# A decoder stage rewritten in another order without hardware loops, a cross attention with two norms exchanged, and the first expert's weights loaded into attention buffers

## The edit

In the decoder both hardware loops become Python loops, so that every body is straight-line code, and the order of work inside a body is rewritten on all engines: on TensorE the transposes of the norm (`T1`) come after the output transposes (`OS`, `OT`), and the last row scores of the next group (`row_scores(n + 1, 1, 2)`) after the fourth tile of the hidden layer, not after the second; GpSimd adds the two bias rows (`add_row`) ahead of the eight `hidden_low` and no longer between them. In the cross attention VectorE scales the last norm before the norm of the sum. The first expert's weights are loaded, while the cross attention ends, into the buffers of the probabilities, and their halves are written into those of queries and keys by two operations each of ScalarE and VectorE at the head of the last cross body, instead of at the start of the experts' block.

```diff
--- before.py
+++ after.py
@@ -262,10 +262,10 @@
 
         a, f, b, t = ((lambda *x, on=on: [(stage, k) for stage, *ks in x for k in ks] if on else [])
                       for on in (ahead, front, back, tail))
-        out = f(("V", 0, 1)) + b(("OS", 0)) + a(("T1", 0)) + b(("OS", 1, 2)) + a(("T1", 1)) + b(("OS", 3))
-        out += t(("Y", 0)) + b(("OT", 0, 1)) + a(("QK", 0)) + f(("MT", 2)) + a(("QK", 1)) + b(("OP", 0, 1))
-        out += a(("QK", 2)) + t(("Y", 1)) + f(("MT", 3)) + t(("Y", 2)) + b(("T2", 0)) + a(("QK", 3)) + b(("T2", 1))
-        out += t(("Y", 3)) + a(("MT", 0)) + b(("H", 0, 1, 2, 3, 4, 5, 6, 7)) + a(("MT", 1))
+        out = f(("V", 0)) + b(("OS", 0, 1, 2, 3)) + f(("V", 1)) + b(("OT", 0)) + a(("T1", 0)) + b(("OT", 1))
+        out += t(("Y", 0)) + a(("T1", 1)) + b(("OP", 0)) + f(("MT", 2)) + b(("OP", 1)) + a(("QK", 0, 1, 2))
+        out += t(("Y", 1)) + f(("MT", 3)) + t(("Y", 2)) + b(("T2", 0, 1)) + a(("QK", 3)) + t(("Y", 3))
+        out += b(("H", 0, 1, 2, 3)) + a(("MT", 0)) + b(("H", 4, 5, 6, 7)) + a(("MT", 1))
         return out + [None] * (-len(out) % R)
 
     PRE, HEAD, SECOND = tiles_of(True, False, False, False), tiles_of(True, True, False, False), \
@@ -306,17 +306,15 @@
         run(PRE, -1, NG - 1, 1, 0)
         run(HEAD, 0, 0, 2, 0)
         run(SECOND, 1, 1, 3, 0)
-        with eng.Fori(0, L - 1) as l:
-            with eng.Fori(2, NG - 2) as g:
+        for l in range(L - 1):
+            for g in range(2, NG - 1):
                 run(STEADY, l * NG + g, g, 0, None)
-            run(STEADY, l * NG + NG - 2, NG - 2, 0, None)
             run(STEADY, l * NG + NG - 1, NG - 1, 1, l + 1)
             run(STEADY, l * NG + NG, 0, 2, l + 1)
             run(STEADY, l * NG + NG + 1, 1, 3, l + 1)
         n = (L - 1) * NG
-        with eng.Fori(2, NG - 2) as g:
+        for g in range(2, NG - 1):
             run(STEADY, n + g, g, 0, None)
-        run(STEADY, n + NG - 2, NG - 2, 0, None)
         run(LAST, n + NG - 1, NG - 1, 0, None)
         run(TAIL, n + NG, 0, 0, None)
         run(END, n + NG + 1, 1, 0, None)
...
@@ -570,62 +568,63 @@
                 key_scores(n, 0, 0)
                 row_scores(n, 2, 0)
                 values(kind, n, 0)
+            if back:
+                turn_outputs(kind, n, 0)
+                turn_outputs(kind, n, 1)
+            if front:
+                key_scores(n, 0, 1)
+            if back:
+                turn_outputs(kind, n, 2)
+                turn_outputs(kind, n, 3)
+            if front:
+                row_scores(n, 2, 1)
                 values(kind, n, 1)
             if back:
-                turn_outputs(kind, n, 0)
+                pe.wait_ge(on_in.sem, on_in.after(n - 1))
+                turn(kind, n, "OT", 0, OT_ps, On)
             if ahead:
                 pe.wait_ge(z1.sem, z1.after(n + 1))
                 turn(kind, n, "T1", 0, T1_ps, z[0])
             if front:
-                row_scores(n, 2, 1)
-                key_scores(n, 0, 1)
-            if back:
-                turn_outputs(kind, n, 1)
-                turn_outputs(kind, n, 2)
-            if ahead:
-                turn(kind, n, "T1", 1, T1_ps, z[0])
-            if front:
+                key_scores(n, 0, 2)
                 row_scores(n, 2, 2)
-                key_scores(n, 0, 2)
-            if back:
-                turn_outputs(kind, n, 3)
+            if back:
+                turn(kind, n, "OT", 1, OT_ps, On)
             if tail:
                 shrunk(kind, n, 0)
-            if back:
-                pe.wait_ge(on_in.sem, on_in.after(n - 1))
-                turn(kind, n, "OT", 0, OT_ps, On)
             if front:
                 row_scores(n, 3, 0)
                 key_scores(n, 1, 0)
-            if back:
-                turn(kind, n, "OT", 1, OT_ps, On)
+            if ahead:
+                turn(kind, n, "T1", 1, T1_ps, z[0])
+            if back:
+                if swap == 3:
+                    part_ready("o", l)
+                attended(kind, n, 0)
+            if front:
+                turn_maxima(kind, n, n, 2)
+                attend(n, 0)
+                key_scores(n, 1, 1)
+                row_scores(n, 3, 1)
+            if back:
+                attended(kind, n, 1)
             if ahead:
                 if swap == 1:
                     part_ready("qkv", l)
                 queries_keys(kind, n, 0)
-            if front:
...
@@ -634,41 +633,40 @@
             if ahead:
                 row_scores(n + 1, 0, 0)
             if front:
-                key_scores(n, 2, 1)
...
-                row_scores(n + 1, 0, 2)
-            if front:
-                key_scores(n, 3, 0)
-            if back:
-                turn(kind, n, "T2", 1, T2_ps, z[1])
             if tail:
                 shrunk(kind, n, 3)
             if front:
                 key_scores(n, 3, 1)
             if ahead:
-                row_scores(n + 1, 1, 0)
+                row_scores(n + 1, 0, 2)
             if front:
                 attend(n, 2)
                 key_scores(n, 3, 2)
             if ahead:
-                row_scores(n + 1, 1, 1)
-                turn_maxima(kind, n, n + 1, 0)
+                row_scores(n + 1, 1, 0)
             if back:
                 if swap == 3:
                     part_ready("f1", l)
                 hidden(kind, n, 0)
                 hidden(kind, n, 1)
             if ahead:
-                row_scores(n + 1, 1, 2)
+                row_scores(n + 1, 1, 1)
             if back:
                 hidden(kind, n, 2)
                 hidden(kind, n, 3)
+            if ahead:
+                row_scores(n + 1, 1, 2)
+                turn_maxima(kind, n, n + 1, 0)
+            if back:
                 hidden(kind, n, 4)
                 hidden(kind, n, 5)
                 hidden(kind, n, 6)
...
                 weights(l, "f2")
             if back:
                 gelu(kind, n, 0)
-            if ahead:
-                max_row(kind, n + 1, 0)
-            if back:
-                gelu(kind, n, 1)
                 gelu_high(kind, n, 0)
                 gelu_high(kind, n, 1)
+                gelu(kind, n, 1)
+                gelu(kind, n, 2)
                 gelu_high(kind, n, 2)
-                gelu(kind, n, 2)
                 gelu_high(kind, n, 3)
                 gelu(kind, n, 3)
+            if ahead:
+                max_row(kind, n + 1, 0)
+            if back:
                 gelu(kind, n, 4)
...
@@ -1006,61 +996,64 @@
                 query_bias(l)
             if front:
                 maxima(n, 2, 0)
-            if swap == 1:
-                weights(l, "qkv")
             if back:
                 outputs(kind, n, 0)
-            if front:
-                maxima(n, 2, 1)
-            if back:
                 outputs(kind, n, 1)
                 outputs(kind, n, 2)
                 outputs(kind, n, 3)
-            if ahead:
...
@@ -1106,30 +1099,30 @@
         def body(kind, n, g, swap, l, ahead, front, back, tail):
             if swap == 2:
                 pool.wait_ge(row_in[0].sem, row_in[0].after(l))
+            if front:
+                values(n, 0)
+                values(n, 1)
             if ahead:
                 query_key_low(n + 1, 0)
                 query_key_low(n + 1, 1)
-            if front:
-                values(n, 0)
-                values(n, 1)
-            if ahead:
                 query_key_low(n + 1, 2)
-                query_key_low(n + 1, 3)
-            if back:
-                hidden_low(n, 0)
-                hidden_low(n, 1)
+            if back:
                 if swap == 3:
                     pool.wait_ge(row_in[2].sem, row_in[2].after(l))
                 pool.wait_ge(z2.sem, z2.after(n - 1))
                 add_row(group(g, -1), 2, xb2)
-                hidden_low(n, 2)
-                hidden_low(n, 3)
             if front:
                 if swap == 2:
                     pool.wait_ge(row_in[1].sem, row_in[1].after(l))
                 pool.wait_ge(z1.sem, z1.after(n))
                 add_row(g, 1, xb1)
-            if back:
+            if ahead:
+                query_key_low(n + 1, 3)
+            if back:
+                hidden_low(n, 0)
+                hidden_low(n, 1)
...
@@ -1298,7 +1292,15 @@
         sp.dma_start(ctx32[:, :, :], dram["ctx"][:, :, 0:GB * S]).then_inc(ctx_in.sem, 16)
         sp.dma_start(w_raw[:, :], dram["cross_weights"]).then_inc(s_w_in, 16)
 
+        def first_expert(i):
+            sp.wait_ge(O_ps.sem, O_ps.after(NG - 1, C - 1 + i))
+            sp.dma_start(expert_raw(shared, i), dram["expert_weights"][0, :, i * KD * F:(i + 1) * KD * F])\
+              .then_inc(s_e_raw[i], 16)
+
         for n in BODIES:
...
@@ -1630,7 +1632,15 @@
             act.wait_ge(route.sem, route.after(n, TT + 2))
             act.activation(power[:, :, :], less[:, :, :], ACT.Exp).then_inc(powers.sem, 1)
 
+        def first_expert(i):
+            act.wait_ge(O_ps.sem, O_ps.after(NG - 1))
+            act.wait_ge(s_e_raw[i], 16)
```

(222 more changed lines are left out.)

17 lines of the change are left out of this document (4 added, 13 removed).

## What the kernel has to compute

```python
def layer(x):                                  # 4 of them: D = 256, 16 heads of 16, F = 1024
    xn = layer_norm(x, ln1_w, ln1_b)
    x = x + mha(xn, causal_mask + alibi)       # softmax(q @ k.T / 4 + mask) @ v, then @ Wo.T + bo
    xn = layer_norm(x, ln2_w, ln2_b)
    return x + gelu(xn @ ffn1.T + b1) @ ffn2.T + b2

def reference(x, ctx, ...):                    # x: 16 x 256 x 256, ctx: 16 x 120 x 192
    x = layernorm(x + final_norm(four_layers(x)))
    x = layernorm(x + cross_attention(x, ctx))           # 16 heads, then relu network 256-512-256
    logits = x @ Wr + br                       # 8 experts, softmax over the top two, all experts computed
    return layernorm(x + sum_e weight_e * (gelu(x @ W1_e + b1_e) @ W2_e + b2_e))
```

## Baseline

| | |
|---|---|
| median of 3 executions | 3777.93 us (3769.64 to 3788.14) |
| profiled execution | 3773.66 us, span 3771.8 us |
| mean granted TensorE clock | 0.963 of full |
| busy: PE, DVE, ACT, POOL | 3436.3 (91%), 2322.1 (62%), 1912.1 (51%), 1446.3 us (38%) |
| instructions | 97610 |

### One profiled run, no edit

The page is one execution under the profiler, slowest core; times in us unless marked ns, Lnnn a source line. Parts: engine busy times, 40 slices in busy tenths (PEclk is TensorE's granted clock), DMA queues, the critical chain, the costliest instruction groups (busy, mean ns, idle before and its releaser), DMA issues. The chain is left out here.

```text
span 3771.8 us, 97610 instructions
## 1 busy us (share of the span) xinstructions
PE 3436.3 (91%) x37088; PEld 2367.8 (63%) x37088; DVE 2322.1 (62%) x4708; ACT 1912.1 (51%) x2769; POOL 1446.3 (38%) x1340
## 2 busy tenths in 40 slices
PE   5889998989989899989994889699999999999998
PEld 3566666666666666666663555466666666666666
DVE  5777777777776777777734788544344343434356
ACT  4666767667666667676662667223222222323222
POOL 1233333333332323333433543244444444444443
PEclk8999999999999999999997899899999999999999
DMA  3100111101110001101001121300000000000000
GB/s 115 39 28 28 39 49 32 36 22 33 50 43 28 28 27 50 45 25 36 23 15 55 59 67 45 129 0 23 0 23 11 12 23 0 23 0 12 0 17 28
DMA packets 103915, 124.49 MB, mean 33 GB/s; under 512 B 17665, under 2 KB 94209, under 8 KB 101121
## 3 DMA queue, kind: packets, MB, share of 16 engines
q1 hardware_dynamic: 103520, 118.78, 9.5%
HBM read 50.13 MB, written 8.39 MB: 16 GB/s over the span
## 5 line engine op out<-in xcount | busy, mean ns | idle before, releaser
L2240 POOL TENSOR_TENSOR e_hT<-e_h,e_hT 128x512 f16<-128x512 f32 x512 | 591.5, 1157 | 780.7 <-DVE e_hT L2206 780.7
L75 PE MATMUL bank<-e_half,e_hT 128*128 128x256 f16 x6144 | 712.1, 273 | 1.5 <-POOL e_hT L2240 1.4
L991 DVE TENSOR_REDUCE mx<-maxima_pair 128x4 f16<-128x1024 f32 (+1 forms) x384 | 470.1, 1224 | 377.0 <-PE maxima_pair L482 375.3
L75 PEld LDWEIGHTS bank<-e_half,e_hT 128*128 128x128 f16 x6144 | 599.9, 98 | 126.4 <-issue 2.3
L2206 DVE CAST e_hT<-e_h 128x512 f16<-128x512 f32 x512 | 299.0, 587 | 454.1 <-ACT e_h L2164 454.1
L75 PE MATMUL bank<-xT,w_half 128*128 128x512 f16 x2304 | 536.0, 383 | 29.1 <-ACT mrow L770 18.3
L1091 POOL TENSOR_TENSOR QK<-qk,QK 128x512 f16<-128x512 f32 x128 | 148.2, 1158 | 1026.2 <-ACT QK L721 984.7
L789 ACT ACTIVATE PR<-scores_pair 128x1024 f32<-128x1024 f32 x384 | 393.4, 1024 | 177.4 <-PE scores_pair L499 97.8
L2164 ACT ACTIVATE e_h<-scores_pair,e_b 128x512 f32<-128x512 f32 x256 | 176.1, 688 | 493.7 <-PE scores_pair L75 444.5
L2164 ACT ACTIVATE e_h<-maxima_pair,e_b 128x512 f32<-128x512 f32 x256 | 175.9, 687 | 459.6 <-PE maxima_pair L75 445.8
L1098 POOL TENSOR_TENSOR hT<-h,hT 128x512 f16<-128x512 f32 x256 | 291.8, 1167 | 295.9 <-ACT hT L776 295.9
(11 more groups left out here) (166 smaller groups left out, 5620.1 us busy)
## 6 DMA issues: line engine op xcount, KB each, us to landing
QS<-QK SPq DMA_DIRECT2D x240, 128.0 KB, 2.1
KS<-QK SPq DMA_DIRECT2D x192, 128.0 KB, 2.1
e_raw<-in_expert_weights SPq DMA_DIRECT2D x16, 1024.0 KB, 5.0
w_raw<-in_weights SPq DMA_DIRECT2D x48, 256.0 KB, 3.1
c_x<-in_x SPq DMA_DIRECT2D x8, 512.0 KB, 4.0
xT_halves<-c_xT SPq DMA_DIRECT2D x16, 256.0 KB, 2.7
out<-e_z SPq DMA_DIRECT2D x8, 512.0 KB, 2.9
x<-in_x SPq DMA_DIRECT2D x1, 3584.0 KB, 15.4
```

The source lines that it names most:

```text
L75: last = pe.matmul(out, stat(a, k), mov(b, k), start=(k == 0 and n == 0), stop=(k == tiles - 1 and n == 2))
L991: dve.tensor_reduce(out, src, AX.X, ALU.max, negate=True).then_inc(mx_in.sem, 1)
L2240: pool.tensor_tensor(low, h32[:, m % 2, :], hT[odd][0][:, m, :], ALU.subtract)\
```

## Forecast, written ahead of the run

TensorE, 91% busy, was taken as the bound; its idle time was to fall by 72 us (decoder), 8 (cross attention) and 5 (experts), 85 us, less some 5 for unseen waits: 80 us, to 3698 us, range 3650 to 3755.

## On the chip

The edit saved 3.6% of the run time.

The changed kernel takes 3642.55 us (3637.52 to 3642.92) against 3775.26 us, a ratio of 0.9644 with a 95% interval of 0.9627 to 0.9661. It was forecast faster, at 3698 us with a range down to 3650: the direction was right, the size was not, a gain of 133 us against a forecast 80.

The account below looks back on a forecast made before the run.

Parts of the forecast that it names:

- The new order gives two thirds of 81 us of waits back, about 55 us: Decoder: of the 44.7 us of first-norm waits and the 36 us beside them, two thirds come back, about 55 us.
- the 36 us that unrolling was to add to them: Decoder: 14 unrolled bodies would wait for the first norm too, about 2.6 us each.
- the 3 to 4 us that were forecast: Decoder: with the bias additions out of GpSimd's stretch, the norm was to end 3 to 4 us sooner.
- 72 us: Decoder total: 17 us from unrolling alone plus 55 us of waits given back by the new order.
- Unrolling alone saves 17 us: Decoder loops: straight-line code removes 53.4 us of stalls, but 14 bodies then wait 2.6 us each, leaving 17 us.
- TensorE has other work before the norm's transposes: Decoder: row scores starting the norm come two hidden tiles (2.6 us) later, but TensorE has other work before the transposes.
- The rival, that the later row scores start the norm too late in every body, 3844 us: Decoder: 32 bodies lose 2.6 us more and gain only the 17 us, ending at 3844 us; chance of slower 0.07.
- Cross attention 8 us: Cross attention: last norm comes one scaling sooner, about 2 us undisturbed, in some five of seven waits, about 8 us.
- experts 5 us: Experts' start: most of the 15.3 us wait goes, less VectorE's two splits ahead of the last router; net 5 us.
- a loss that was forecast: Experts: VectorE's two splits, 2.28 us each, now stand ahead of the last group's router.

## Afterwards

### Why the prediction was wrong

**The main cause.** Of the 133 us, about 88 come from one move on an engine that is 38% busy: GpSimd adds two bias rows ahead of its work on the low halves of the hidden layer (the second of the two float16 halves of each number) instead of in the middle of it. With the old kernel's loops written out, that move alone took the time from 3735.3 to 3647.1 us; undone in the changed kernel alone, it took 3642.6 to 3813.7 us. Before, GpSimd ran 14.5 us without a gap while VectorE computed the next group's first norm, a chain of a dozen tiny operations, and each of these took 0.65 to 1.1 us, until the GpSimd instruction beside it ended, where 0.16 is its undisturbed time. TensorE waited for that norm at a body's head, or hid the wait behind a loop's jump. The written-out loops give another 38 us, measured by themselves, and the cross attention and the experts' weights together some 3.5 us, less than can be told from nothing.

**The new order gives two thirds of 81 us of waits back, about 55 us: the waits were sized right, and TensorE's clock behind them was priced at nothing.** This is the step that failed. The 81 us are the waits for the first norm, 44.7 us, and the 36 us that unrolling was to add to them. The old kernel with its loops written out and GpSimd's order changed, set against the same kernel with only the loops written out, shows what failed: the norm took 11.2 us in place of 15.0, about the 3 to 4 us that were forecast, and TensorE's idle time in the decoder fell by 53.8 us. But its busy time fell as well, by 33.1 us for the same matmuls, and the sum had no term for that: it priced a wait by its length alone. In the changed kernel, behind a wait of 2.27 us, twelve matmuls took 4.45 us that took 2.76 ahead of it, at a granted clock of 0.59; behind one of 1.07 us the clock stayed at 1.00. Over the decoder of the whole change TensorE's busy time fell by 33.2 us, beside 93.7 us of idle time; 72 us had been forecast for both.

**Unrolling alone saves 17 us: too small, 38 us.** The trade was right: 53.4 us of stalls behind jumps went, and the waits for the norm rose from 44.7 to 81.8 us, 37 us of it back. What the sum left out stood in the same list of waits: 25 waits of about 0.7 us among the hidden layer's matmuls (18.3 us), and short ones for the norm's transposed copy (5.2 us, 1.6 left). All but that vanished with the loops. With the 33 us above, these some 21 us make up the difference between the 127 us of the decoder and the 72 forecast.

**TensorE has other work before the norm's transposes: worth nothing beside GpSimd's move.** With TensorE, ScalarE and VectorE in the old order, and only GpSimd's changed, the decoder ended at 1896.9 us, in the changed kernel at 1899.9.

**The rival, that the later row scores start the norm too late in every body, 3844 us: a loss of that kind is real.** With the bias additions back between the low halves, the new order took 3813.7 us, 78 us more than the old order with the additions in that same place and no loops (3735.3). The later start of the norm fits that, but no run moved the row scores alone. The loss did not come to pass because the norm, 15.7 us before, takes 9.5.

**Cross attention 8 us, experts 5 us: some 3.5 us together.** In the cross attention one scaling less ahead of the last norm was worth 1.3 us in four of its seven waits, not some 2 us in five (four such scalings take 1.38 us where GpSimd doesn't disturb them), and the waits for the maxima grew by 3.5 us, two of them, of 1.2 us each, right behind the norm's: it seems that what was moved forward moved other operations back. At the experts' start most of the 15.3 us was to go, but 8.9 us are left, because the load of the experts' input ended only then; and the two splits of 2.28 us ahead of the last router made a wait of 5.1 us where 1.5 stood, a loss that was forecast. That leaves 2.8 us of the 5.

Left open: which of the new order's other moves help and which hurt, since together they come to nothing beside GpSimd's; what GpSimd's move gives with the loops kept, which no run tried; and what inside a looped body made the 0.7 us waits. They also stay out of the new order with its loops kept.

### What to carry to other kernels

Look for tiny dependent operations that take several times their usual time: another engine's work beside them is a cause to test early, however little that engine is used, and moving 5.5 us of such work to an idle stretch cost nothing here. Price a wait on TensorE with the matmuls behind it: where the granted clock behind it is low, removing the wait can be worth more than its length, here 33 us beside 54 us of idle time. And before a large reordering is credited, run its smallest part alone.

### What was not expected of the hardware

At each jump back to a loop's head TensorE stood still for 3.1 to 4.4 us (14 times, 53.4 us), and part of that hid a wait for the norm, while straight-line code, at fewer instructions (92882 against 97610), showed one such stall of 1.0 us in the decoder. The Trainium skill, "Runtime: NRT & Kernel Launch", section "Instruction fetch mechanics", says that a taken branch out of the fetched pages stalls until the target's page is loaded; the stalls agree with that, though no run here shows the loading itself.

How VectorE loses time beside GpSimd is uneven: reductions from PSUM and the statistics keep their time (1.22 and 1.4 us in either kernel), while a 128x4 step takes 0.16 us alone, and one that starts while a GpSimd instruction runs lasts until that ends. While GpSimd ran without a gap, one step ended with each of its instructions, so that a step took 0.65 us beside additions of 0.70 us and 1.08 beside low halves of 1.13.
